# Another order of step -1 on four engines of a gated cross-attention kernel

## The chip, the cores and the metric

One core of a Trainium2 chip. Its engines are TensorE (PE), VectorE (DVE), ScalarE (ACT) and GpSimd (POOL), each with an instruction queue of its own, and SyncE (SP), which issues the DMAs. They are tied together by semaphores written out by hand. The metric is the device time of one execution, in microseconds.

## The reference

Sixteen batches of 112 rows of 512 channels (x) attend to 375 context rows of 256 channels. The last 16 context rows, the "extra keys", have projections and a normalisation of their own and a softmax of their own, whose result is added. A two-expert feed-forward follows.

```python
def _L0_xattn_ref(x, y, ...):
    y_dca = y[:, -DCA:, :]                       # DCA = 16
    y_main = y[:, :-DCA, :]
    kv_dca = (y_dca @ Wkv_dca + bkv_dca).reshape(b, DCA, 2, H, HD)    # H = 16, HD = 32
    k_dca = _ln(kv_dca[:, :, 0], kn_dca_w, kn_dca_b)
    v_dca = kv_dca[:, :, 1]
    q = _ln((x @ Wq + bq).reshape(b, s1, H, HD), qn_w, qn_b)
    kv = jnp.concatenate([y_main @ Wk + bk, y_main @ Wv + bv], axis=-1)
    ...
    k = _ln(kv[..., :HD], kn_w, kn_b)
    ctx = _attn(q, k, v) + DCA_WEIGHT * _attn(q, k_dca, v_dca)
    return ctx @ Wo + bo

x = x + jnp.tanh(g_xattn[0]) * _L0_xattn_ref(_layernorm(x, axis=-1), ctx_1024, ...)
x = x + jnp.tanh(g_ffn[0]) * _L0_ffn_ref(_layernorm(x, axis=-1), ...)
```

_ln normalises each head's 32 channels; _L0_ffn_ref sends each row through one of two experts.

## The kernel before

**Steps.** The attention runs over the 16 batches in a pipeline. A step has up to four parts: a projects the K2 and V tiles of batch b+1 and finishes its keys and queries; c does scores, exponentials and weighted sums of batch b; d mixes the output of batch b-1; e normalises x and projects K0, Q and K1 of batch b+2. Step -2 has only e (with batch 0), step -1 has a and e (batch 0's K2 and values, batch 1's K0, Q, K1), step 0 has a, c, e, and from step 1 on all four, twelve of them in a loop of six turns. Every engine runs the same list of steps with its own body; between(-1), between(0) and between(1) are pieces that it does ahead of step -1, 0 and 1.

**Keys and queries.** K0, K1, K2 are three tiles of a batch's keys (128, 128 and 112 rows), Q its queries. One tile goes: TensorE projects it in fp32 as hi and lo parts into a bank work; VectorE adds the bias (add_bias, t_kb), which frees the bank; ScalarE squares it (t_sq); VectorE takes the sum of each head (head_var, t_r, t_ve); ScalarE makes a guess of 1/sqrt (guess, t_lnv, t_y); GpSimd does affine: four small operations on 16 columns (t_newton, t_r), then three on 512 columns (t_ka, lines 994, 998, 1000); ScalarE copies it to fp16 twice (high, stack_k or stack_q); GpSimd writes the rest (low, line 1009); SyncE transposes the stack by DMA into kT or qT (turn, line 407). stack_k is shared: high of K1 waits until K0 is turned, high of K2 until K1 is, high of the next K0 until K2 is. TensorE's first product of a batch (tops, line 1152) waits for all four turned tiles and for kd_copied, GpSimd's copy of the batch's extra keys.

**Extra keys.** All 16 x 16 of them are done once, in two tiles of 128 (t = 0, 1), in step -1. dca_product projects keys into pkd and values into pvd; dca_take adds the bias to the keys (d_kb); dca_square, dca_variance, dca_guess and dca_norm are the normalisation, the last one nine VectorE operations: three on 16 columns, three products and sums on 512 (lines 542, 544, 546) and three copies into stack_d (550 to 552). dca_value copies the values (vd). dca_turn transposes stack_d on TensorE and dca_keep copies it to kdT. SyncE stores vd after vd_used and reloads it batch by batch.

**What else is in step -1.** The bias row: TensorE multiplies the value biases with Wo (pb, line 1241, value_row) and VectorE adds it to row bo (line 658, bias_row). hi and low split a weight matrix into its two parts (line 776 on ScalarE, 519 on VectorE); those of wo and wv lie here. gaps on GpSimd sets the constant columns of the value tiles; it waits for both value products, vd_ready. context_high and context_low split the context of the next batch but one (y_hi, y_lo), row_stats and row_center normalise its x.

**Orders.** All orders are written out by hand. In step -1 before the change VectorE does both tiles of extra keys whole (between(-1)) ahead of add_bias of K2; ScalarE does tile 0's square, value and guess, then high Q, tile 1's square, value and guess, hi of wo, square K2; both dca_keep stand around high of K1, late in the step, and high of K2 behind square of K0; GpSimd waits for vd_ready and does gaps ahead of low Q. TensorE does all four products of the extra keys, with the bias row's matmuls between the two tiles, ahead of K2.

SyncE's order in step -1 is: turn K0, turn Q, store of vd, turn K1, turn K2, first reload of vd, then load(2, 0), which fetches x and context of batch 2. That load waits for xb of batch 0 (line 1070, xb_ready), which GpSimd makes in between(0), behind affine Q of batch 1. Behind it stand the first expert weights (w_raw) and the turns of batch 1.

Of the kernel before, what the change touches and what calls it, by code (L numbers as in the profile page):

```python
# [229 lines left out]
def attend(nc, a, w, rows, norms, kdT, vd_dram, gates, identf, identh, x1_dram, ring, raw, first_in, late, mask,  # L230
           before):
    with ExitStack() as ctx:
# [140 lines left out]
        with nc.Block() as block:  # L373
# [116 lines left out]
            def _(dve):  # L490
# [148 lines left out]
                def body(st):  # L639
# [9 lines left out]
                    if st.c:  # L649
                        shifts(st.b, 1)  # L650
                    if st.e:
                        row_stats(m, st.parity)
                    if st.a:
                        head_var(n, "K2")
                    if is_step(st, -1):
                        dve.wait_ge(value_row, 1)
                        dve.wait_ge(loaded["bo"], 16)
                        nv.tensor_tensor(rows["bo"][:, :], pb[:, :], rows["bo"][:, :], ALU.add).then_inc(bias_row, 1)
                        low("wo")
# [83 lines left out]
                def between(b):  # L743
                    if b == -1:
                        center_row("bkd", bkd)
                        low("wv")
                        dca_take(0)
                        dca_variance(0)
                        dve.wait_ge(loaded["kd"], 32)
                        dca_norm(0)  # L750
                        dca_take(1)
                        dca_variance(1)
                        dca_norm(1)
# [12 lines left out]
            def _(act):  # L766
# [106 lines left out]
                def body(st):  # L873
# [4 lines left out]
                    if st.a:  # L878
                        high(n, "Q")
                    if is_step(st, -1):  # L880
                        dca_square(1)
                        dca_value(1)
                        dca_guess(1)
                        hi("wo")
                    if st.c:
                        exps(st.b, 0, (2,))
                    if st.a:
                        square(st, n, "K2")
                        values(st, "V0")
                    if st.d:  # L890
                        high_rows(st, "cT", c_hi, s["c_hi_ready"])
                    if st.a:
                        guess(n, "K2")
                        values(st, "V1")
# [12 lines left out]
                    if is_step(st, -1):  # L907
                        dca_keep(0)
                    if st.a:
                        high(n, "K1")  # L910
                    if is_step(st, -1):
                        dca_keep(1)
# [9 lines left out]
                    if st.a:  # L922
# [46 lines left out]
                def between(b):  # L969
                    if b == -1:  # L970
                        dca_square(0)
                        dca_value(0)
                        dca_guess(0)
# [4 lines left out]
            def _(pool):  # L978
# [39 lines left out]
                def body(st):  # L1018
# [5 lines left out]
                    if st.e:  # L1024
                        context_low(m, st.parity)
                    if st.a:
                        low(n, "K1")
                        affine(n, "K2")
                        if is_step(st, -1):
                            pool.wait_ge(kept, 2 * ND)  # L1030
# [42 lines left out]
                def between(b):  # L1073
                    if b == -1:
                        pool.wait_ge(vd_ready, ND)
                        gaps(0, consts)
                    elif b == 0:
# [20 lines left out]
            def _(pe):  # L1098
# [127 lines left out]
                def between(b):  # L1226
                    if b == -1:
# [3 lines left out]
                        for t in range(ND):  # L1231
                            if t:
                                pe.wait_ge(added, t)
                                pe.wait_ge(vd_used, t)
                            dca_product(pkd, "wkd", t).then_inc(kd_ready, 1)
                            dca_product(pvd, "wvd", t).then_inc(vd_ready, 1)
                            if t == 0:
                                pe.wait_ge(value_cols, 1)
                                pe.wait_ge(loaded["wo"], 16)
                                for k in range(KC):  # L1240
                                    last = nt.matmul(pb[:, :], bv_cols[:, k:k + 1].to_broadcast([P, P]),
                                                     raw_of["wo"][:, k, :], start=k == 0, stop=k == KC - 1)
                                last.then_inc(value_row, 1)
                        pe.wait_ge(lo_done["wv"], 1)
# [7 lines left out]
                def body(st):  # L1252
# [8 lines left out]
                    if is_step(st, -1):  # L1261
                        dca_turn(0)
# [549 lines left out]
```

## Time and profile before

| | us |
|---|---|
| median of 3 runs | 857.16 |
| lowest, highest | 856.15, 862.37 |
| profiled execution | 856.61 |
| its span | 854.9 |
| busy: PE, DVE, POOL, ACT | 761.9, 587.2, 489.4, 410.2 |

The profiled execution is one run with the profiler's records. Busy is the time in which an engine had an instruction in work; the span runs from the first instruction to the last. Step -1 lies between 34 and 81 us of the span, and the loop between about 130 and 560 us.

### The profile page before, as it was taken

The numbers are of one execution on the slowest core, as the hardware profiler recorded it, in microseconds if no ns is written. First come the engines' busy times: TensorE is split into PE (matmuls) and PEld (weight loads), VectorE is DVE, ScalarE is ACT, GpSimd is POOL, SyncE is SP. The second block draws the span as 40 slices with busy tenths as digits, with TensorE's granted clock in tenths as the row PEclk, the third lists the DMA queues.
The fourth block names the chain that finished last, engine by engine and source line by source line (L and its number), as shares of the span: only waits on it lengthen the run. The fifth ranks groups of instructions, "written<-read, shape, count | busy, mean of one in ns | idle before, by whom it ended". The sixth has DMA issues, their size and how long they took to land. (4 is left out here: it accounts for less than half of the span.)

```text
span 854.9 us, 16055 instructions
## 1 busy us (share of the span) xinstructions
PE 761.9 (89%) x4853; PEld 597.0 (70%) x4853; DVE 587.2 (69%) x1245; ACT 410.2 (48%) x834; POOL 489.4 (57%) x698
## 2 busy tenths in 40 slices
PE   1565898999999999999999999999775999999996
PEld 1343676777777777777777777777563787887885
DVE  7883576877877877877877867866268556565652
ACT  4335455656666666666567567543154122222221
POOL 1536787788788788788788888860042112322310
PEclk9877799999999999999999999988877899999999
DMA  6722733443343443443443443330073001101100
GB/s 191 200 73 50 152 80 70 94 104 74 90 105 71 93 103 69 97 97 71 101 91 73 106 86 76 81 79 13 6 259 127 13 26 38 50 19 45 51 25 25
DMA packets 149816, 69.96 MB, mean 82 GB/s; under 512 B 133678, under 2 KB 137774, under 8 KB 149776
## 3 DMA queue, kind: packets, MB, share of 16 engines
q1 hardware_dynamic: 147376, 62.11, 31.4%
q0 software_dynamic: 2400, 7.34, 2.5%
q8 instruction: 22, 0.36, 0.2%
q14 instruction: 18, 0.15, 0.0%
HBM read 29.82 MB, written 8.68 MB: 45 GB/s over the span
## 5 line engine op out<-in xcount | busy, mean ns | idle before, releaser
L608 DVE TENSOR_REDUCE peak<-top 112x24 f32<-112x384 f32 x256 | 130.4, 551 | 85.8 <-PE top L1152 85.7
L1183 PEld LDWEIGHTS pv_acc<-v,p 128*112 128x112 f32 (+1 forms) x1536 | 156.9, 179 | 18.9 <-issue 12.8
L1183 PE MATMUL pv_acc<-v,p 128*112 128x66 f32 (+2 forms) x1536 | 163.3, 264 | 5.4 <-DVE ctx_parts L625 3.1
L857 ACT ACTIVATE p<-score 128x448 f32<-128x448 f32 x192 | 96.9, 539 | 54.6 <-PE score L1169 50.9
L1489 POOL DMA_INDIRECT out<-x_tile,index x15 | 16.0, 1064 | 132.1 <-DVE x_tile L1570 132.1
L1709 PE MATMUL hidden<-up_split,xt_hi 128*128 (+1 forms) x240 | 79.5, 414 | 6.0 <-DVE down_split L1512 4.3
L1152 PE MATMUL top<-kT,qT 128*112 128x384 f16 x256 | 70.4, 349 | 9.1 <-DMA kT<-stack_k 6.0
L1725 PE MATMUL result<-down_split,h_hi 128*128 (+1 forms) x240 | 76.6, 400 | 1.1 <-DVE h_lo L1563 1.1
L1009 POOL TENSOR_TENSOR stack_k<-t_ka,stack_k 128x512 f16<-128x512 f32 (+1 forms) x48 | 55.9, 1164 | 36.0 <-ACT stack_k L826 36.0
L994 POOL TENSOR_TENSOR t_ka<-t_kb,t_r 128x512 f32<-128x512 f32 x64 | 67.2, 1049 | 5.0
L998 POOL TENSOR_TENSOR t_ka<-t_ka,row_kn_w 128x512 f32<-128x512 f32 (+1 forms) x48 | 66.4, 1383 | 3.8
L806 ACT ACTIVATE t_sq<-t_kb 128x512 f32<-128x512 f32 x64 | 40.2, 628 | 57.3 <-DVE t_kb L590 32.6
L1000 POOL TENSOR_TENSOR t_ka<-t_ka,row_kn_b 128x512 f32<-128x512 f32 (+1 forms) x48 | 61.4, 1278 | 3.8
L1169 PE MATMUL score<-qT,kT 128*128 128x112 f16 x768 | 61.6, 218 | 1.7 <-ACT p L857 1.1
L1169 PEld LDWEIGHTS score<-qT,kT 128*128 128x128 f16 x768 | 47.0, 105 | 22.5 <-issue 10.3
L1709 PEld LDWEIGHTS hidden<-up_split,xt_hi 128*128 128x128 f32 x240 | 45.8, 196 | 16.7 <-issue 6.8
L1665 ACT ACTIVATE up_and_gelu<-up_and_gelu,keep 128x512 f32<-128x512 f32 x30 | 21.7, 724 | 66.2 <-DVE up_and_gelu L1550 66.2
L598 DVE TENSOR_REDUCE t_r<-t_sq 128x16 f32<-128x512 f32 x64 | 43.4, 678 | 12.4 <-ACT t_sq L806 12.4
L1725 PEld LDWEIGHTS result<-down_split,h_hi 128*128 128x128 f32 x240 | 44.1, 188 | 10.8 <-issue 1.3
L1108 PE MATMUL work<-wv_hi,y_hi 128*128 128x512 f32 (+1 forms) x96 | 43.2, 451 | 8.3 <-DVE t_kb L590 8.3
L848 ACT ACTIVATE qT<-work 8x448 f16<-8x448 f32 x64 | 34.3, 536 | 31.3 <-PE work L1159 30.5
L1709 PE MATMUL hidden<-up_split,xt_lo 128*128 (+1 forms) x120 | 48.5, 405 | 0.0
(236 smaller groups left out, 1774.3 us busy)
## 6 DMA issues: line engine op xcount, KB each, us to landing
y_raw<-in_ctxT SPq DMA_DIRECT2D x16, 375.0 KB, 3.9
x_raw<-in_x SPq DMA_DIRECT2D x16, 224.0 KB, 3.3
x_scratch<-x SPq DMA_DIRECT2D x16, 224.0 KB, 3.3
w_raw<-in_W0aT SPq DMA_DIRECT2D x3, 512.0 KB, 6.8
w_more<-in_W0bT SPq DMA_DIRECT2D x3, 512.0 KB, 6.2
vd_scratch<-vd SPq DMA_DIRECT2D x1, 1056.0 KB, 5.0
v<-vd_scratch SPq DMA_DIRECT2D x16, 66.0 KB, 2.1
w_raw<-in_Wq SPq DMA_DIRECT2D x1, 1024.0 KB, 7.8
```

The source lines that it names most:

```text
L598: link(nv.tensor_reduce(r[0:m, :], heads(sq[0:m, :]), AX.X, ALU.add))
L608: nv.tensor_reduce(peak[:, g % 2, 0:W // SEG, h], top[h % 2][0:T, 0:W].rearrange("t (s k) -> t s k", k=SEG), AX.X, ALU.max)\
L857: ns.activation(p[g % 2][k][:, :], score[(3 * g + k) % 2][:, 0:G * T], ACT.Exp, scale=SCALE).then_inc(s["exp_ready"], 1)
L994: ng.tensor_tensor(heads(ka[0:m, :]), heads(kbs[k][0:m, :]), r.unsqueeze(2).to_broadcast([m, H, HD]), ALU.mult)\
L998: link(ng.tensor_tensor(heads(ka[0:m, :]), heads(ka[0:m, :]), norms[kind + "_w"][0:m, :].unsqueeze(1).to_broadcast([m, H, HD]), ALU.mult))
L1000: ng.tensor_tensor(heads(ka[0:m, :]), heads(ka[0:m, :]), norms[kind + "_b"][0:m, :].unsqueeze(1).to_broadcast([m, H, HD]), ALU.add)\
L1009: ng.tensor_tensor(stacks[tile][0:m, :, at:at + HD], heads(ka[0:m, :]), stacks[tile][0:m, :, 0:HD], ALU.subtract).then_inc(s["low_ready"], 1)
L1152: nt.matmul(top[h % 2][0:T, 0:W], qT[par][:, G * g + h, :], kT[par][:, G * g + h, :], start=True, stop=True).then_inc(s["top_ready"], 1)
L1169: last = nt.matmul(score[(3 * g + k) % 2][:, h * T:(h + 1) * T], kT[st.parity][:, G * g + h, one(k, P)], qT[st.parity][:, G * g + h, :], s ...
L1183: last = nt.matmul(pv[0:T, h * VW:h * VW + width], p[g % 2][k][0:USED[k], cols], v[st.parity][0:USED[k], G * g + h, :], start=k == 2, stop ...
L1709: last = nt.matmul(hidden[j][:, :], (x_hi, x_lo)[x][:, k, :], pick(ups, e, y, k * F + j * HALF, HALF), start=m == 0, stop=m == len(parts) - 1)
L1725: last = nt.matmul(result[:, :], (h_hi, h_lo)[x][:, f, :], pick(downs, e, y, f * C, C), start=m == 0, stop=m == len(parts) - 1)
```

## The change

No operation is added or taken away. The order of step -1 changes on four engines; SyncE's stays.

- TensorE: after the first tile's two products it does K2's projection, then the second tile's two products, V0, dca_turn(0), V1, V2, the bias row's matmuls, dca_turn(1).
- VectorE: dca_take(0) ahead of low wv; after dca_variance(0) comes add_bias of K2, then dca_norm(0), dca_take(1), row_stats, dca_variance(1), head_var K2, dca_norm(1), and the bias row and low wo as before.
- ScalarE: high Q ahead of dca_guess(0); then square K2, dca_value(1), V0, high K1, dca_square(1), dca_guess(1), guess K2, dca_keep(0), V1, xn, V2, y_hi and row guess as before, hi wo, high K2, dca_keep(1).
- GpSimd: low Q and affine K1 ahead of the wait for vd_ready and of gaps; then low K1, affine K2, context_low, low K2, and after the wait for the kept copies the copy of the extra keys.

```diff
@@ VectorE, body
+                    if is_step(st, -1):
+                        dve.wait_ge(loaded["kd"], 32)
+                        dca_norm(0)
+                        dca_take(1)
                     if st.e:
                         row_stats(m, st.parity)
+                    if is_step(st, -1):
+                        dca_variance(1)
                     if st.a:
                         head_var(n, "K2")
                     if is_step(st, -1):
+                        dca_norm(1)
                         dve.wait_ge(value_row, 1)
@@ VectorE, between(-1)
                         center_row("bkd", bkd)
+                        dca_take(0)
                         low("wv")
-                        dca_take(0)
                         dca_variance(0)
-                        dve.wait_ge(loaded["kd"], 32)
-                        dca_norm(0)
-                        dca_take(1)
-                        dca_variance(1)
-                        dca_norm(1)
@@ ScalarE, body
-                    if st.a:
+                    if st.a and not is_step(st, -1):
                         high(n, "Q")
+                    if st.c:
+                        exps(st.b, 0, (2,))
+                    if st.a:
+                        square(st, n, "K2")
                     if is_step(st, -1):
+                        dca_value(1)
+                    if st.a:
+                        values(st, "V0")
+                    if is_step(st, -1):
+                        high(n, "K1")
                         dca_square(1)
-                        dca_value(1)
                         dca_guess(1)
-                        hi("wo")
...
                     if st.a:
                         guess(n, "K2")
+                    if is_step(st, -1):
+                        dca_keep(0)
+                    if st.a:
                         values(st, "V1")
...
                     if is_step(st, -1):
-                        dca_keep(0)
-                    if st.a:
+                        hi("wo")
+                        high(n, "K2")
+                        dca_keep(1)
+                    elif st.a:
                         high(n, "K1")
-                    if is_step(st, -1):
-                        dca_keep(1)
...
-                    if st.a:
+                    if st.a and not is_step(st, -1):
                         high(n, "K2")
@@ ScalarE, between(-1)
                         dca_square(0)
                         dca_value(0)
+                        high(0, "Q")
                         dca_guess(0)
@@ GpSimd, body
                         low(n, "Q")
                         affine(n, "K1")
-                    if st.e:
-                        context_low(m, st.parity)
-                    if st.a:
+                    if is_step(st, -1):
+                        pool.wait_ge(vd_ready, ND)
+                        gaps(0, consts)
                         low(n, "K1")
                         affine(n, "K2")
-                        if is_step(st, -1):
-                            pool.wait_ge(kept, 2 * ND)
+                        context_low(m, st.parity)
+                        low(n, "K2")
+                        pool.wait_ge(kept, 2 * ND)
+                        ng.tensor_copy(kT[npar][:, :, MAIN:W],
+                                       kdT[:, :, one(n, DCA)]).then_inc(s["kd_copied"], 1)
...
@@ TensorE, body
                     if st.a:
                         project(st, "K2")
                     if is_step(st, -1):
+                        pe.wait_ge(added, 1)
+                        pe.wait_ge(vd_used, 1)
+                        dca_product(pkd, "wkd", 1).then_inc(kd_ready, 1)
+                        dca_product(pvd, "wvd", 1).then_inc(vd_ready, 1)
+                        pe.wait_ge(lo_done["wv"], 1)
+                    if st.c:
+                        scores(st, 0, (2,))
+                    if st.a:
+                        project(st, "V0")
+                    if is_step(st, -1):
                         dca_turn(0)
...
                     if is_step(st, -1):
+                        pe.wait_ge(value_cols, 1)
+                        pe.wait_ge(loaded["wo"], 16)
+                        for k in range(KC):
+                            last = nt.matmul(pb[:, :], bv_cols[:, k:k + 1].to_broadcast([P, P]),
+                                             raw_of["wo"][:, k, :], start=k == 0, stop=k == KC - 1)
+                        last.then_inc(value_row, 1)
                         dca_turn(1)
```

The corresponding lines leave between(-1) of TensorE and of GpSimd.

## Rows read from the trace of the kernel before

**Rows 1.** Timeline, ScalarE: start us, us, engine, line, operation, out<-in, count (idle before, releaser)

```profile
171.41 0.71 ACT L832 ACTIVATE xn<-x_raw,x_neg 112x512 f32<-112x512 f32 x1
...
526.15 0.71 ACT L832 ACTIVATE xn<-x_raw,x_neg 112x512 f32<-112x512 f32 x1
```

**Rows 2.** Timeline, VectorE, step 1

```profile
129.87 0.69 DVE L759 TENSOR_REDUCE mean<-wg 112x1 f32<-112x512 f32 x1 [2.62 <-POOL wg L1090]
```

**Rows 3.** Timeline, ScalarE, steps -1 and 0

```profile
51.51 1.90 ACT L776 ACTIVATE wo_hi<-raw_wo 128x2048 fp32r<-128x2048 f32 x1
...
65.91 1.92 ACT L794 ACTIVATE kdT<-top 128x1024 f16<-128x1024 f16 x2
67.72 0.63 ACT L826 ACTIVATE stack_k<-t_ka 128x512 f16<-128x512 f32 x1
...
105.92 0.63 ACT L826 ACTIVATE stack_k<-t_ka 128x512 f16<-128x512 f32 x1 [1.14 <-DMA kT<-stack_k]
```

**Rows 4.** Timeline, SyncE's queue, issues in step 0

```profile
95.40 6.97 SPq L407 DMA_TRANSPOSE kT<-stack_k  x1
```

**Rows 5.** Waits of SyncE's queue, 30 to 110 us: total, times, longest

```profile
SPq L90 <- POOL xb L1070: 13.1, 1, 13.1
```

**Rows 6.** Timeline, GpSimd, steps -1 and 0

```profile
54.25 1.59 POOL L1000 TENSOR_TENSOR t_ka<-t_ka,row_kn_b 128x512 f32<-128x512 f32 x1
65.76 1.77 POOL L1015 TENSOR_TENSOR y_lo<-y_raw,y_hi 128x750 fp32r<-128x750 f32 x1 [9.92 <-ACT y_hi L841]
...
75.39 1.16 POOL L1009 TENSOR_TENSOR stack_k<-t_ka,stack_k 112x512 f16<-112x512 f32 x1 [0.40 <-ACT stack_k L826]
76.62 0.21 POOL L989 TENSOR_TENSOR t_newton<-t_y 128x16 f32<-128x16 f32 x1
...
82.28 1.16 POOL L1009 TENSOR_TENSOR stack_k<-t_ka,stack_k 128x512 f16<-128x512 f32 x1 [0.74 <-ACT stack_k L826]
85.19 0.21 POOL L989 TENSOR_TENSOR t_newton<-t_y 112x16 f32<-112x16 f32 x1 [1.75 <-ACT t_y L813]
...
91.20 1.29 POOL L1070 TENSOR_TENSOR xb<-x_raw,row_bo 112x512 f32<-112x512 f32 x1
```

**Rows 7.** Timeline, TensorE, step -1 to the first product of step 0

```profile
37.02 3.59 PE L1241 MATMUL pv_acc<-raw_wo,bv_cols 128*128 128x512 f32 x8
43.72 0.77 PE L1198 MATMUL score<-wkd_hi,yd_hi 128*128 128x512 f32 x1 [3.10 <-ACT vd L788]
...
59.28 0.80 PE L1108 MATMUL work<-wv_hi,y_hi 128*128 128x512 f32 x1 [7.45 <-DVE t_kb L590]
...
80.93 0.86 PE L1152 MATMUL top<-kT,qT 128*112 128x384 f16 x2 [5.99 <-DMA kT<-stack_k]
```

**Rows 8.** Busy time by stretch: length, then PE, PEld, DVE, ACT, POOL (count), PEclk, DMA, GB/s

```profile
59.30:80.90 21.60, 12.52 (x50) 9.20 (x51) 8.42 (x17) 12.12 (x23) 12.75 (x18) 0.74 0.26 49
...
43.70:46.40 2.70, 2.68 (x6) 2.16 (x7) 1.92 (x7) 1.47 (x4) 0.00 (x0) 0.50 0.00 0
...
59.30:63.30 4.00, 4.00 (x10) 3.02 (x11) 3.89 (x9) 2.57 (x6) 0.00 (x0) 0.50 0.00 0
...
80.90:90.50 9.60, 8.61 (x28) 5.46 (x29) 6.96 (x13) 3.03 (x8) 6.64 (x10) 0.50 0.00 0
```

**Rows 9.** Timeline, VectorE, step -1

```profile
39.64 2.17 DVE L519 TENSOR_TENSOR wv_lo<-raw_wv,wv_hi 128x1024 fp32r<-128x1024 f32 x1
...
45.24 0.69 DVE L542 TENSOR_TENSOR d_kn<-d_kb,d_r 128x512 f32<-128x512 f32 x1
...
53.07 1.65 DVE L542 TENSOR_TENSOR d_kn<-d_kb,d_r 128x512 f32<-128x512 f32 x1
...
61.61 2.28 DVE L519 TENSOR_TENSOR wo_lo<-raw_wo,wo_hi 128x2048 fp32r<-128x2048 f32 x1
...
71.77 0.68 DVE L590 TENSOR_TENSOR t_kb<-work,row_bk 128x512 f32<-128x512 f32 x1
...
73.22 0.69 DVE L598 TENSOR_REDUCE t_r<-t_sq 128x16 f32<-128x512 f32 x1 [0.77 <-ACT t_sq L806]
```

More of the change, by code:

```diff
@@ L877, in body @@
                         exps(st.b, 0, (0, 1))
-                    if st.a:
+                    if st.a and not is_step(st, -1):
                         high(n, "Q")
-                    if is_step(st, -1):
-                        dca_square(1)
-                        dca_value(1)
-                        dca_guess(1)
-                        hi("wo")
                     if st.c:
@@ L888, in body @@
                         square(st, n, "K2")
+                    if is_step(st, -1):
+                        dca_value(1)
+                    if st.a:
                         values(st, "V0")
+                    if is_step(st, -1):
+                        high(n, "K1")
+                        dca_square(1)
+                        dca_guess(1)
                     if st.d:
@@ L1023, in body @@
                         affine(n, "K1")
-                    if st.e:
-                        context_low(m, st.parity)
-                    if st.a:
+                    if is_step(st, -1):
+                        pool.wait_ge(vd_ready, ND)
+                        gaps(0, consts)
                         low(n, "K1")
                         affine(n, "K2")
-                        if is_step(st, -1):
-                            pool.wait_ge(kept, 2 * ND)
+                        context_low(m, st.parity)
[3 more added lines that the diff above has]
+                                       kdT[:, :, one(n, DCA)]).then_inc(s["kd_copied"], 1)
+                    elif st.e:
+                        context_low(m, st.parity)
+                    if st.a and not is_step(st, -1):
+                        low(n, "K1")
+                        affine(n, "K2")
                         ng.tensor_copy(kT[npar][:, :, MAIN:W],
@@ L1073, in between @@
                 def between(b):
[L1074 to L1077, printed above, removed]
+                    if b == 0:
                         pool.wait_ge(lo_done["wv"], 1)
@@ L1230, in between @@
                         pe.wait_ge(lo_done["wvd"], 1)
[L1231 to L1244, printed above, removed]
+                        dca_product(pkd, "wkd", 0).then_inc(kd_ready, 1)
+                        dca_product(pvd, "wvd", 0).then_inc(vd_ready, 1)
                     elif b == 0:
@@ L1261, in body @@
                     if is_step(st, -1):
-                        dca_turn(0)
+                        pe.wait_ge(added, 1)
[3 more added lines that the diff above has]
+                        pe.wait_ge(lo_done["wv"], 1)
                     if st.c:
@@ L1266, in body @@
                         project(st, "V0")
+                    if is_step(st, -1):
+                        dca_turn(0)
                     if st.d:
```

## The prediction

> **What bounds the kernel now.** I first asked where a stage this early can show at the end. The chain that ended last is followed back only to 621 us, so it says nothing of the start. The attention loop in front of it is rigid: the centring of x on ScalarE comes at 171.41 us and, eleven steps on, at 526.15 us, 32.25 us a step [rows 1]. A time won ahead of the loop is therefore kept, if it is won on the thing that starts the loop. So the question is what held the last wait before it.
>
> Read back from the loop. In step 1 VectorE stands 2.62 us for a GpSimd subtraction, wg [rows 2], and GpSimd comes to it with hardly a pause from step 0, where ScalarE's high of K1 waits for a transposing DMA [rows 3]. That DMA was issued at 95.40 us, behind the loads of x, y and the first expert weights [rows 4]. SyncE issues those behind one wait of 13.1 us for xb, the residual that GpSimd makes last in its chain: affine of batch 1's Q from 85.19 us, gate times row, xb from 91.20 to 92.49 us [rows 5, 6]. **The end of xb, 92.49 us, is the number to move.** Everything after it hangs on it rigidly; what TensorE gains in step -1 counts only if it moves xb.
>
> Ahead of xb stand two chains. One is TensorE's first product of step 0, at 80.93 us after 5.99 us for K2's transposed keys [rows 7], then VectorE's maxima, head variance of Q, guess, affine Q. The other is GpSimd's affine of batch 1's K0 (from 76.62 us), low K0 (82.28 us), affine Q [rows 6]. Both start late for one reason: VectorE did both normalisations of the extra keys before add_bias of K2. TensorE stood 7.45 us for that bias [rows 7], ScalarE got to high of K1 at 67.72 us [rows 3], and K2's affine could follow only then. In the last 21.60 us before the first product TensorE is busy 12.52 us, at a mean granted clock of 0.74 [rows 8]: holes, not work, are the bound.
>
> **The change, part by part.** No operation is added or removed; the DMAs are those of before and SyncE's order stays. So the cost is in the order alone, and I lay it out as a schedule by the trace's durations.
>
> *Until 44 us.* dca_take(0) goes ahead of low wv, 39.64 instead of after 41.81 us [rows 9]. wv_lo waited for GpSimd until 40.7 anyway and ends at 41.8 still. ScalarE's dca_value(0) so ends at about 41.5 and the second products start there, 43.72 in rows 7: 2.2 us won. high Q goes ahead of dca_guess(0); low Q on GpSimd then runs 42.1 to 43.3 and the small variance of tile 0 has to wait it out, so the guess ends at 43.9 us. K2's product (6 matmuls) lies in the gap of TensorE at 37 us at no cost, and its bias is added at 43.3 to 44.0 us.
>
> *dca_norm(0).* Where GpSimd is idle, a 128x512 product of it takes 0.69 us; beside GpSimd's affine of K1 the same line took 1.65 us [rows 9], and GpSimd's own last add, 1.27 us where nothing is beside it, 1.59 us [rows 6]. Its three large operations and three copies took 4.29 us alone in tile 0 and 7.0 us beside the affine in tile 1. Now tile 0 gets affine K1 beside it, so I take 7.0: 43.9 to 51.0 us (4.3 and 7.9 are the bounds, the latter if the last subtraction also waits for low K1). This is the price of moving K2's bias ahead. The Trainium skill, "SBUF — State Buffer", section "Who interferes with whom", says that a VectorE operation with two inputs in SBUF and a GpSimd operation that reads SBUF lock each other out for a whole instruction, and who starts first decides; the trace agrees, with 1.65 against 0.69 us. Without that rule norm(0) would be 2.7 us shorter, and the rule speaks against this change.
>
> TensorE meanwhile does V0 and then waits for stacked until 51.0 us: dca_turn(0) to 52.9, V1, V2 to about 56.7, the bias row's matmuls (3.59 us [rows 7]) to 60.3 us. high K1 is issued on ScalarE as soon as affine K1 is done, about 49.1 us, 18.6 us earlier than in rows 3, and low K1 and its transpose are done near 55.7: off the path.
>
> *Affine K2.* After norm(0): take(1), row_stats, variance(1) and K2's head variance on VectorE, 3.4 us by their durations; ScalarE's guess K2 ends at 54.9 and affine K2 starts on GpSimd at 55.0 us. It is 4.9 us alone. norm(1) starts beside it at 54.4. Letting them alternate instruction by instruction, as in the 1.65 and 1.59 us rows, GpSimd is held some 1.7 us: affine K2 ends at 61.6, norm(1) at 60.5 us. Bounds: 60.0 with no loss, 62.5.
>
> *The port at 61 us.* ScalarE, after guess K2: dca_keep(0) (1.92 us [rows 3]), V1, xn, V2, y_hi, row guess, hi wo (1.90 us [rows 3]), done at 61.15 us. VectorE ends the bias row at 61.1, so low wo (2.28 us alone [rows 9]) asks for its operands at 61.2 us, while GpSimd is in the last add of affine K2. It gets its turn at 61.6 and holds GpSimd to 63.7. context_low (1.77 us [rows 6]) then ends at 65.4, low K2 at 66.6 us. That costs 2.1 us against the other order, which I treat as a rival.
>
> *K2's keys, step 0's first product.* From low K2 (75.39 to 76.55 us, rows 6) to the product at 80.93 were 4.4 us; 66.6 + 4.4 = 71.0 us. The kept copies are done at 64.6, so kd_copied is behind low K2 only. The queries end at 71.3, so the product starts at 71.4: 9.5 us earlier, and the 5.99 us idle in rows 7 is nearly gone.
>
> *xb.* This is where the 9.5 us shrinks. TensorE stands from 62.2 for y_lo (65.4) and does K0 of batch 1 at the low clock (granted 0.50, six matmuls in 2.7 us, as from 43.70 us in rows 8), to 68.3 us. Bias, square, reduction (in the trace the reduction starts 1.45 us after the bias, 71.77 to 73.22, and takes 0.69 [rows 9]), variance and guess: affine K0 at 71.2 us instead of 76.62. From there 5.66 us to low K0 (76.62 to 82.28 [rows 6]), 1.16 for it, 0.1; the guess for Q is ready before that, so affine Q starts at 78.1 us without the 1.75 us pause of before; then 7.30 us to the end of xb (85.19 to 92.49 [rows 6]): 71.2 + 5.66 + 1.16 + 0.1 + 7.3 = **85.4 us, 7.1 us earlier than 92.49**.
>
> **Sum.** The profiled execution took 856.61 us, a span of 854.9 and 1.7 around it, 0.55 below the median of 857.16. 856.6 - 7.1 = **849.5 us**, 0.83% less. Within this case the 0.9 us on norm(0) and some tenths in hand-overs make 848.7 to 851.
>
> **Rivals.**
> *GpSimd first at 61 us.* If affine K2 ends before low wo asks (0.4 us of margin decide), context_low runs 61.6 to 63.4, low wo waits, TensorE starts K0 at 63.5, and x_lo behind low wo sets add_bias K0 at 66.1: xb comes at 83.2, 9.3 us earlier, 847.3 us (846 to 848.2). For it: V1 and V2 late by half a microsecond would do it. Against: by the durations VectorE asks first. By the rule of the Trainium skill named above either is possible, since it lets the order decide.
> *TensorE does not get its clock back.* It stands from 47.1 to 51.1 us. After the gap of 3.10 us it was granted 0.50, the 1.2 GHz level, for 2.7 us, after that of 7.45 us for 4.0 us [rows 8], and then the higher one. If it stays low, V2 ends 1.5 us later and the bias row's matmuls take 7.2 us instead of 3.59, value_row comes at 65.4 us, dca_turn(1) and K0 behind it at 70.7: 2.4 us later, 851.9 us (851 to 854). For: from 80.90 us, with pauses between its products, it had 0.50 for 9.6 us [rows 8]. Against: this stretch is turns, V1 and V2 without a pause, like the two that were back within 4.0 us.
> *No lock between the two engines of consequence.* norm(0) at 4.3 and affine K2 at 4.9: 12 us gained, 844.5. The 1.65 us row is against it.
> *Slower.* The loop is entered with its engines in other positions to each other (the first product gains 9.5, xb 7.1 us), and could settle into a pattern with a longer step, at the place where GpSimd's affine and VectorE's variances take turns. It decides from 0.6 us a step (12 steps x 0.6 = 7.2 us); with 1.2 us it gives 864. Against it: the step is 32.25 us throughout rows 1, although in rows 1 and 2 the first steps were irregular, so the loop pulls itself straight.
>
> **How the numbers follow.** Forecast 0.47; GpSimd first 0.28; clock 0.13; no lock 0.06; slower 0.06. 846.0 to 852.5 holds all of the forecast, nearly all of the second, and half of the clock case: 0.8. About 1% (8.6 us) is what a measurement of this kernel tells from no change. Faster by more: most of GpSimd first (0.22), no lock (0.06), a little of the forecast (0.02): 0.30. Slower by more: 0.04. Within: 0.66.
>
> **What would show it.** In the changed profile: the second products of the extra keys start near 41.5 us; VectorE's dca_norm(0) has operations of 1.1 to 1.7 us; stack_d is turned at about 51 us behind a wait of some 4 us; ScalarE's high K1 at 49 us; low wo with more than 2.3 us and y_lo at 65.4 us (or y_lo at 63.4: the first rival); first product of step 0 at 71.4; xb ends at 85.4; the loop's step still 32.25 us. I am wrong if xb does not set SyncE's loads, or if 92.49 minus its new end isn't the difference of the spans.

## The result, and the profile after

The changed kernel takes 848.79 us in the median of six executions (847.57 to 852.87), the one before 857.19 us. The ratio is 0.9884, 95% interval 0.9858 to 0.9911: 1.2% less. The two medians by themselves are 8.4 us apart, 1.0%. Measured again, beside the kernels of the experiments, the ratio was 0.9868 (0.9827 to 0.991). The forecast was 849.5 us with a range of 846.0 to 852.5. The profiled execution took 847.88 us, its span is 846.1 us against 854.9.

The timeline of ScalarE shows that the loop is entered 10.1 us earlier and keeps its step: (516.12 - 161.34) / 11 = 32.25 us, as in [rows 1].

```profile
161.34 0.71 ACT L834 ACTIVATE xn<-x_raw,x_neg 112x512 f32<-112x512 f32 x1
...
516.12 0.71 ACT L834 ACTIVATE xn<-x_raw,x_neg 112x512 f32<-112x512 f32 x1
```

TensorE's timeline in step -1 is to be held against [rows 7]. The second tile of extra keys starts at 41.31 instead of 43.72 us. The 7.45 us for K2's bias are gone; in their place stand 3.28 us for dca_norm(0), and V2 no longer waits for anybody. The first product of step 0 starts at 70.30 instead of 80.93 us, after 1.63 us of waiting instead of 5.99.

```profile
41.31 0.47 PE L1211 MATMUL score<-wkd_hi,yd_hi 128*128 128x512 f32 x1 [3.07 <-ACT vd L790]
...
50.53 1.89 PE L1221 MATMUL top<-identh,stack_d 128*128 128x128 f16 x16 [3.28 <-DVE stack_d L552]
...
56.87 3.59 PE L1284 MATMUL pv_acc<-raw_wo,bv_cols 128*128 128x512 f32 x8
...
62.99 0.47 PE L1121 MATMUL work<-wk_hi,y_hi 128*128 128x512 f32 x1 [1.25 <-issue]
...
70.30 0.50 PE L1165 MATMUL top<-kT,qT 128*112 128x384 f16 x2 [1.63 <-DMA kT<-stack_k]
```

VectorE's timeline shows dca_norm(0) beside GpSimd's affine K1. Rows of 1.42, 1.66 and 1.37 us stand where 0.69, 0.69 and 0.43 would be without company, as the 1.65 in [rows 9]; the nine operations take 6.9 us, from 43.55 to 50.48 (7.0 was forecast). At 61.11 us low wo asks for its operands, and its row is 3.93 us long instead of the 2.28 of [rows 9].

```profile
44.91 1.42 DVE L544 TENSOR_TENSOR d_kn<-d_kn,kd_w 128x512 f32<-128x512 f32 x1
46.36 1.66 DVE L546 TENSOR_TENSOR d_kn<-d_kn,kd_b 128x512 f32<-128x512 f32 x1
48.06 1.37 DVE L550 CAST stack_d<-d_kn 128x512 f16<-128x512 f32 x1
...
61.11 3.93 DVE L519 TENSOR_TENSOR wo_lo<-raw_wo,wo_hi 128x2048 fp32r<-128x2048 f32 x1
```

GpSimd's timeline has the other side. The small operations of affine K2, 0.21 us in [rows 6], are up to 0.66 us long beside dca_norm(1). Its last add ends at 61.15 us, and y_lo (context_low) begins at 61.12, a hundredth after low wo asked: **GpSimd had its turn first**, y_lo ends at 62.90, low wo follows, and low K2, asked for at 62.85, takes 3.22 us because it waits for that. Batch 1's affine K0 starts at 68.41 (76.62 before), Q's at 75.32 (85.19), and xb runs from 81.35 to 82.62 us (91.20 to 92.49).

```profile
54.39 0.66 POOL L997 TENSOR_TENSOR t_newton<-t_y 112x16 f32<-112x16 f32 x1 [2.54 <-ACT t_y L815]
...
59.88 1.27 POOL L1008 TENSOR_TENSOR t_ka<-t_ka,row_kn_b 112x512 f32<-112x512 f32 x1
61.12 1.78 POOL L1023 TENSOR_TENSOR y_lo<-y_raw,y_hi 128x750 fp32r<-128x750 f32 x1
62.85 3.22 POOL L1017 TENSOR_TENSOR stack_k<-t_ka,stack_k 112x512 f16<-112x512 f32 x1
...
68.41 0.21 POOL L997 TENSOR_TENSOR t_newton<-t_y 128x16 f32<-128x16 f32 x1 [1.89 <-ACT t_y L815]
...
75.32 0.21 POOL L997 TENSOR_TENSOR t_newton<-t_y 112x16 f32<-112x16 f32 x1
...
81.35 1.27 POOL L1086 TENSOR_TENSOR xb<-x_raw,row_bo 112x512 f32<-112x512 f32 x1
```

ScalarE does high K1 at 49.17 us instead of 67.72 [rows 3], and SyncE's queue issues the turn of batch 1's K0 at 85.53 us instead of 95.40 [rows 4], still behind a wait for xb that is now 13.7 us long [rows 5].

```profile
49.17 0.63 ACT L828 ACTIVATE stack_k<-t_ka 128x512 f16<-128x512 f32 x1 [1.28 <-POOL t_ka L1008]
```

```profile
85.53 6.67 SPq L407 DMA_TRANSPOSE kT<-stack_k  x1
```

```profile
SPq L90 <- POOL xb L1086: 13.7, 1, 13.7
```

By stretches (columns as in [rows 8]) TensorE is busy 18.76 us in the 25.10 us after 34.20. Its clock was at 0.50, the 1.2 GHz level, for the 5.2 us of dca_turn(0), V1 and the start of V2, and at 1.00 from 62.9 us on, through K0's product and the queries.

```profile
34.20:59.30 25.10, 18.76 (x70) 13.67 (x69) 22.21 (x39) 13.91 (x29) 19.46 (x27) 0.80 0.43 104
...
50.50:55.70 5.20, 5.17 (x24) 4.36 (x25) 4.92 (x15) 2.95 (x7) 2.50 (x4) 0.50 0.53 101
62.90:70.30 7.40, 4.68 (x19) 3.10 (x19) 5.43 (x9) 3.39 (x7) 5.14 (x7) 1.00 0.38 72
```

**Where the 8.8 us of the span come from.** Executions differ before step -1 begins, by the landing of the first weights. So I count from the first product of the extra keys, A (34.20 us before the change), and by three more marks that every profile has. The columns are differences of start times in the timelines: A; A to the start of xb; xb to xn of loop step 3 (161.34 us above); then to xn of the last step; from there to the end.

| kernel (profiled execution) | A | A to xb | xb to loop | loop | rest | span |
|---|---|---|---|---|---|---|
| before | 34.20 | 57.00 | 80.21 | 354.74 | 328.75 | 854.9 |
| changed | 33.85 | 47.50 | 79.99 | 354.78 | 329.98 | 846.1 |
| changed_again | 36.33 | 47.49 | 78.78 | 355.01 | 327.69 | 845.3 |

**Step -1 gives 9.5 us** and nothing else of the kernel moved by design. The 0.35 us in A and the 1.2 us that the experts' part gave back lie in the spread of executions: the same kernel has 2.5 us more in A and 2.3 us less in the rest in its second profile. The stretch from xb to the loop is not rigid either: 79.99 and 78.78 us in the two profiles of one kernel.

### The profile page after: what moved, and what is told of

It reads as the page before. It is cut to its first block and busy times, and to the rows that moved or that the text cites. A ratio compares the mean times of both kernels' runs of the same rounds, so it can differ in the third digit from the quotient of the medians.

```text
span 846.1 us, 16056 instructions
## 1 busy us (share of the span) xinstructions
PE 755.7 (89%) x4853; PEld 592.5 (70%) x4853; DVE 587.2 (69%) x1245; ACT 410.7 (49%) x834; POOL 494.8 (58%) x698
## 5 line engine op out<-in xcount | busy, mean ns | idle before, releaser
L1017 POOL TENSOR_TENSOR stack_k<-t_ka,stack_k 128x512 f16<-128x512 f32 (+1 forms) x48 | 57.9, 1207 | 35.0 <-ACT stack_k L828 34.9
L1738 PE MATMUL result<-down_split,h_lo 128*128 (+1 forms) x120 | 47.4, 395 | 0.0
```

Source lines behind the costliest of these rows:

```text
L1017: ng.tensor_tensor(stacks[tile][0:m, :, at:at + HD], heads(ka[0:m, :]), stacks[tile][0:m, :, 0:HD], ALU.subtract).then_inc(s["low_ready"], 1)
L1738: last = nt.matmul(result[:, :], (h_hi, h_lo)[x][:, f, :], pick(downs, e, y, f * C, C), start=m == 0, stop=m == len(parts) - 1)
```

## The experiments

All are the changed kernel with the edit shown. "A to xb" is the mark of step -1 from the table; kernels that differ only in SyncE's order behind it agree in it to 0.1 us (47.49 to 47.58), while the medians carry the spread of A and of the rest. Ratios are against the kernel before, measured beside each run. The kernel before had medians of 858.92 to 861.34 us there, so times of different experiments are compared by their ratios.

**changed_again**, no edit.

> The changed kernel once more, for two questions. My theory: the place at 61 us is a tie between VectorE's low wo and GpSimd's context_low (61.11 and 61.12 us in the first profile), so it may fall out either way. If GpSimd is first again, xb ends at 82.6 us of the span and the step after the loop's first has xn at 161.3 us; if VectorE is first, y_lo ends near 65 instead of 62.9 us and xb 1.5 to 2.2 us later. Second: from the loop's start to the end the first profile gave back 1.2 of 10.0 us, between 624 and 663 us. If that is the experts' start being different from execution to execution, it differs here again with xn at the same place; if it belongs to the change, it is 1.2 us again. Time 847.5 to 850 us. Rival: the step order decides nothing there and both come out as before.

849.22 us, ratio 0.9868 (0.9827 to 0.991). GpSimd was first again: low wo asks at 63.08 with a row of 4.43 us, y_lo starts at 63.60. A to xb is 47.49, as in the first profile, to 0.01 us. The loss of 1.2 us behind the loop did not come back. So half a microsecond of waiting did not bring low wo its turn. Up to xb the step repeated to 0.01 us, and what varied lay before and behind it.

```profile
63.08 4.43 DVE L519 TENSOR_TENSOR wo_lo<-raw_wo,wo_hi 128x2048 fp32r<-128x2048 f32 x1
63.60 1.77 POOL L1023 TENSOR_TENSOR y_lo<-y_raw,y_hi 128x750 fp32r<-128x750 f32 x1
65.32 3.21 POOL L1017 TENSOR_TENSOR stack_k<-t_ka,stack_k 112x512 f16<-112x512 f32 x1
...
83.82 1.29 POOL L1086 TENSOR_TENSOR xb<-x_raw,row_bo 112x512 f32<-112x512 f32 x1
```

**low_wo_first**

```diff
                         affine(n, "K2")
+                        pool.wait_ge(lo_done["wo"], 1)
                         context_low(m, st.parity)
```

> The changed kernel, with GpSimd's context_low held until low wo is done, so that VectorE has the shared operands first, the case that the prediction called likeliest. By the prediction's working: y_lo ends at 65.0 instead of 62.9 us, TensorE's K0 of batch 1 starts 2.1 us later and at the low clock (+1.2 us), xb ends 2.2 to 3.0 us later (84.8 to 85.6 us), the time rises by as much, to about 850.5 us. Rival, that the first product of step 0 (tops) is what sets the time: low K2 ends at about 66.2 us, as it does now (66.07), so the first product stays near 70.3 us and the time stays.

852.26 us, ratio 0.9914 (0.9886 to 0.9942); A to xb 50.32, 2.8 us more than in the changed kernel. y_lo ends at 65.95 us of a span in which A is 0.8 us later, TensorE's K0 follows 4.75 us of standing and has a granted clock of 0.50 (0.77 us for its first matmul instead of 0.47). Low K2 is where it was, A + 31.3 against A + 29.0 for its start and A + 32.4 against 32.2 for its end, and the first product comes 1.6 us later. This is the case that the prediction called likeliest, measured: 6.7 us won against 57.00, where 7.1 had been worked out. The median is 6.9 us under that of the kernel before, measured beside it.

```profile
64.18 1.77 POOL L1023 TENSOR_TENSOR y_lo<-y_raw,y_hi 128x750 fp32r<-128x750 f32 x1 [2.23 <-DVE wo_lo L519]
65.91 1.16 POOL L1017 TENSOR_TENSOR stack_k<-t_ka,stack_k 112x512 f16<-112x512 f32 x1
71.98 0.22 POOL L997 TENSOR_TENSOR t_newton<-t_y 128x16 f32<-128x16 f32 x1 [4.45 <-ACT t_y L815]
```

**bias_behind_norm**

```diff
-                    if st.a:
+                    if st.a and not is_step(st, -1):
                         add_bias(st, n, "K2")
...
                         dca_norm(0)
+                        add_bias(st, n, "K2")
                         dca_take(1)
```

> The changed kernel with one part undone, the one that its title names: add_bias of K2 stands behind dca_norm(0) again. My theory: ScalarE's square K2 then waits until 50.5 us and holds dca_value(1), V0 and high K1 behind it, so dca_square(1) comes 2 to 3 us later, and with it the variances, guess K2, affine K2 and xb: xb 2.5 to 3.5 us later (85 to 86 us), time about 851 us. Rival: ScalarE and GpSimd have holes there (0.8 to 2.5 us each), so that the bias's place costs nothing, xb stays within 0.5 us and the gain comes from the other moves.

851.07 us, ratio 0.9896 (0.985 to 0.9941); A to xb 50.36, 2.9 us more. The first theory holds: square K2, dca_value(1), V0 and high K1 queue on ScalarE, high K1 starts at 54.22 us of a span with A at 35.44 (A + 18.8 against A + 15.3). The bias's place is worth 2.9 of the 9.5 us, through ScalarE's queue and not through TensorE's bank: TensorE stands 3.27 us for stack_d there, 3.28 in the changed kernel, and for nothing else between the second products and dca_turn(0).

**affine_k1_behind_norm**

```diff
                         low(n, "Q")
+                        if is_step(st, -1):
+                            pool.wait_ge(stacked, 1)
                         affine(n, "K1")
```

> The changed kernel, with GpSimd's affine K1 held until dca_norm(0) is done, so that the two no longer take turns at the operands. If the exclusive turns make norm(0) long, its nine operations go back from 6.9 to about 4.3 us and it ends near 47.9 instead of 50.5 us. If the price of that lock is what bounds xb, xb comes up to 2.6 us earlier. My theory is that it doesn't: affine K1, gaps and low K1 then follow one another from 48 to 55 us and affine K2 starts at 54.5 to 55 us as it does now, so xb moves by under 0.7 us either way, with a chance of later.

851.7 us, ratio 0.9891 (0.985 to 0.9932). dca_norm(0) is as short as expected: its cast is 0.43 us long, and it ends 5.0 us after the start of K2's bias instead of 7.6. But A to xb is 50.67, 3.2 us more, where I had under 0.7. High K1 can start only at 53.49, and dca_square(1) stands behind it on ScalarE, so the second tile's variance came later, not earlier. I had followed GpSimd's queue and missed ScalarE's.

```profile
46.88 0.43 DVE L550 CAST stack_d<-d_kn 128x512 f16<-128x512 f32 x1
```

```profile
53.49 0.63 ACT L828 ACTIVATE stack_k<-t_ka 128x512 f16<-128x512 f32 x1 [5.07 <-POOL t_ka L1008]
```

**k1_free_of_square**, the last edit and:

```diff
-                        high(n, "K1")
                         dca_square(1)
                         dca_guess(1)
+                    if st.a and is_step(st, -1):
+                        high(n, "K1")
```

> As affine_k1_behind_norm, which came out 3.1 us late against my under 0.7, with one more move: ScalarE does dca_square(1) and dca_guess(1) ahead of high K1. My new theory: there the late affine K1 held high K1 (53.5 us) and dca_square(1) behind it, not the lock. With the square free, variance(1) follows norm(0) at once and guess K2 comes 2.5 us earlier, then affine K2 waits only for low K1 (55.8 us after K2's bias at 43.4): from K2's bias to xb 39 to 40 us instead of 41.6, against 38.5 in the changed kernel. Rival: GpSimd's own queue (affine K1, gaps, low K1, affine K2 in a row) is as late as before, and it stays at 41.6.

850.67 us, ratio 0.991 (0.9874 to 0.9947). From K2's bias (43.19) to xb (82.65) 39.5 us, in the range I gave; A to xb 48.48. So the miss of the last run is explained, by 2.2 of its 3.2 us. What is left, 1.0 us more than in the changed kernel, is GpSimd's own row, affine K2 directly behind low K1 (56.04 us, with no pause before it). dca_norm(0) was 2.6 us shorter and nothing came of it in either of the two orders tried; that no other order would win it back is not shown.

```profile
54.38 1.58 POOL L1018 TENSOR_TENSOR stack_k<-t_ka,stack_k 128x512 f16<-128x512 f32 x1
56.04 0.54 POOL L998 TENSOR_TENSOR t_newton<-t_y 112x16 f32<-112x16 f32 x1
```

**k1_high_late**

```diff
-                        high(n, "K1")
                         dca_square(1)
                         dca_guess(1)
...
                     if is_step(st, -1):
+                        high(n, "K1")
                         hi("wo")
                         high(n, "K2")
```

> The changed kernel with one part undone: ScalarE's high K1 stands behind both value copies, xn, y_hi and the row guess again, as before the change, all else as changed. My theory: this is the part that carries most. Low K1 comes only at about 60 us, GpSimd's affine K2 behind it at 61 instead of 54.4 us, and xb 4.5 to 6 us later: from K2's bias to xb 43 to 44.5 us, time 853 to 855 us. Rival: the early bias and early norm carry it, ScalarE's order costs under 1.5 us.

854.98 us, ratio 0.9951 (0.9926 to 0.9976); A to xb 54.53, 7.0 us more (I had 4.5 to 6). GpSimd stands 8.87 us for high K1. My sum lacked TensorE, which then stands 7.61 us for y_lo and has a granted clock of 0.50 for K0's product. **High K1 early, ahead of the value copies, xn and y_hi, carries 7.0 of the 9.5 us.** Its place against dca_square(1) is not what counts: in k1_free_of_square it stood behind that one, and 1.0 us was lost in all. With K2's bias late 2.9 us are lost too; the parts lie in one chain, so they don't add up.

```profile
59.72 1.16 POOL L1017 TENSOR_TENSOR stack_k<-t_ka,stack_k 128x512 f16<-128x512 f32 x1 [8.87 <-ACT stack_k L828]
60.96 0.21 POOL L997 TENSOR_TENSOR t_newton<-t_y 112x16 f32<-112x16 f32 x1
```

**pause_before_xb** and **pause_before_affine_k2**

```diff
+                def pause():
+                    for j in range(4):
+                        ng.memset(idle_tile[:, :], 0.0).then_inc(idled, 1)
+                        pool.wait_ge(idled, j + 1)
...
                         pool.wait_ge(bo_ready, 1)
+                        pause()
                         residual(0, 0)
...  the other kernel:
                         low(n, "K1")
+                        pause()
                         affine(n, "K2")
```

> The changed kernel, with four writes of 128x512 into a tile that nobody reads on GpSimd ahead of batch 0's xb, some 2.1 to 2.6 us. If the end of xb sets the loop's start, as the prediction has it, the loop's xn (161.34 us) and the time move by the whole pause: 163.5 to 164 us, time +2.1 to +2.6. Rival: if the first product of step 0 (TensorE) sets it, the pause lies beside a pause of SyncE only and costs nothing.

> The same four writes, but ahead of affine K2, where GpSimd stands still for 2.54 us anyway (51.9 to 54.4 us). By the schedule they lie in the hole and cost 0 to 0.5 us in xb and in the time. If GpSimd's total work were what bounds step -1, they would cost their length.

The same 2.3 us of GpSimd (the second kernel is called the hole kernel below): ahead of xb they move A to xb by 2.4 us (49.87), in the hole by nothing (47.48). The medians are 851.38 and 848.48 us, 2.9 apart, ratios 0.9877 (0.9847 to 0.9908) and 0.9865 (0.983 to 0.99), which overlap. The two kernels agree in TensorE's first product of step 0 (A + 36.43 and A + 36.40), yet high K1 of batch 1 starts at A + 64.17 and A + 61.34, and wg of step 1 at A + 86.76 and A + 83.93, 2.8 us apart in both. So xb sets the loop and the first product does not.

Against the changed kernel the pause seems to cost only 1.85 us at high K1 (A + 62.30 there), because that kernel loses about a microsecond behind xb at a second meeting of VectorE and GpSimd. A small VectorE operation in the variance of batch 1's K2 (t_ve, 112x16) asks just behind the start of a GpSimd product and takes 1.16 us; in the hole kernel it asks just ahead of it and takes 0.17 us. ScalarE's guess waits for t_ve and has the value copies behind it, TensorE waits for these, and it goes on at A + 55.87 and A + 54.65. Both profiles of the changed kernel have the long form (1.16 and 1.21 us); the pause ahead of xb and the four kernels below have the short one (0.17 to 0.20 us). What brings t_ve forward in the hole kernel is 0.25 us in the landing of x; no edit aimed at it.

```profile
83.76 2.27 POOL L1068 MEMSET idle_tile<- 128x512 f32 x4
86.11 1.28 POOL L1092 TENSOR_TENSOR xb<-x_raw,row_bo 112x512 f32<-112x512 f32 x1
```

From the changed kernel's timelines, then from those of pause_before_affine_k2:

```profile
87.31 1.26 POOL L1006 TENSOR_TENSOR t_ka<-t_ka,row_kn_w 128x512 f32<-128x512 f32 x1
87.44 1.16 DVE L599 TENSOR_SCALAR t_ve<-t_r 112x16 f32<-112x16 f32 x1
```

```profile
89.60 0.17 DVE L600 TENSOR_SCALAR t_ve<-t_r 112x16 f32<-112x16 f32 x1
89.69 1.26 POOL L1007 TENSOR_TENSOR t_ka<-t_ka,row_kn_w 128x512 f32<-128x512 f32 x1
```

The pause itself, ahead of affine K2:

```profile
54.31 2.30 POOL L1069 MEMSET idle_tile<- 128x512 f32 x4
56.79 0.66 POOL L998 TENSOR_TENSOR t_newton<-t_y 112x16 f32<-112x16 f32 x1 [0.18 <-ACT t_y L816]
```

**weights_behind_turns** and **k0_turn_first** (SyncE; the turns are left out of body's list in step 0)

```diff
                         dca_values(1, 1)
+                        turn(1, 1, "K0")
+                        turn(1, 1, "Q")
                         for name in ("wk", "wq"):
...  the other kernel has K0's turn here instead:
                         dca_values(0, 0)
+                        turn(1, 1, "K0")
                         load(2, 0)
```

> The changed kernel with SyncE's order in step 0 changed: batch 1's K0 and Q are turned ahead of the first expert weights (1.5 MB). My theory: K0's turned keys land 4 to 5 instead of 10.5 us after their issue, high K1 of batch 1 comes at 90 to 91 instead of about 96.1 us, GpSimd's affine K2 starts after context_low at 94.5 instead of 98.1 us; what remains bound to the load of x keeps part back. Loop's xn 1.5 to 3.5 us earlier than 161.34, time lower by the same, 845 to 847 us. Rival: xb's load of x alone sets the loop, and the time stays.

> As the last one, and the turn of batch 1's K0 also ahead of the load that waits for xb (its stack is ready at 75.2 us, it is issued at 85.5 us). K0's keys land near 80 us, high K1 of batch 1 is then bound by affine K1 (89.9 us) as in the last one, so it gives no more than that one within 0.5 us. If it does give more, the turn's landing was still the bound there.

846.5 us, ratio 0.9829 (0.9808 to 0.9851), and 849.88 us, ratio 0.9869 (0.9831 to 0.9906). In the profiles high K1 of batch 1 starts at A + 59.86 and A + 61.04 against 62.30: 2.4 us earlier, not the 5 to 6 I gave, and about 1 us of that is the short t_ve, for the hole kernel has A + 61.34 without any change on SyncE. The row tells why it is so little: in the changed kernel high K1 waits for no DMA. It stands behind two exponentials that wait 3.01 us for TensorE's scores, so K0's turn was no longer the last to come, unlike in [rows 3]. The two lie close: with a short t_ve and SyncE's order as it was, high K1 waits for the turn again, 0.15 us in the hole kernel and 0.57 with the pause ahead of xb.

```profile
95.28 0.98 ACT L859 ACTIVATE p<-score 128x448 f32<-128x448 f32 x2 [3.01 <-PE score L1182]
96.15 0.63 ACT L828 ACTIVATE stack_k<-t_ka 128x512 f16<-128x512 f32 x1
```

**earlier_xb**, and **earlier_xb_weights** with the turns ahead of the weights as well

```diff
@@ GpSimd, step -1, behind the copy of the extra keys; it leaves between(0)
+                        pool.wait_ge(bias_row, 1)
+                        pool.wait_ge(tanhs, 1)
+                        ng.tensor_tensor(rows["bo"][:, :], rows["bo"][:, :], gates[:, 0:1].to_broadcast([P, C]),
+                                         ALU.mult).then_inc(bo_ready, 1)
@@ VectorE, step -1: low_rows(st, "xT", ...) behind add_bias(st, m, "K0")
```

> The changed kernel with two moves that only pull xb forward. GpSimd multiplies row bo with the gate (1.04 us) in its pause of 1.9 us ahead of batch 1's affine K0 instead of ahead of xb; VectorE adds K0's bias of batch 1 ahead of x_lo (0.54 us). If xb is the bound, the time from K2's bias to the start of xb falls from 38.5 us by 1.6 to 36.9 us, the loop starts as much earlier and the time falls by 1.6 us, to about 847 us. TensorE's first product of step 0 does not move or comes up to 0.3 us later; if that were the bound, the time would stay or rise.

> Both moves of the run before, and batch 1's K0 and Q turned ahead of the expert weights, which alone took 2 us off the medians of the same call. If the two lie one behind the other on one chain, their gains add: 3.5 us under the changed kernel, 844.5 to 846 us. If the weights' order hides what xb gives (a context_low or y load that is late then), it is no better than the weights' order alone, 846.5 us.

849.3 us, ratio 0.9883 (0.9846 to 0.9921), and 850.9 us, ratio 0.9898 (0.9862 to 0.9934). From K2's bias to xb it is 37.07 us, 36.9 was expected; A to xb is 46.10 and 46.18, 1.4 and 1.3 us less than in the changed kernel, and high K1 of batch 1 comes at A + 60.14 in the first, 2.2 us earlier than in the changed kernel and 1.2 us earlier than in the hole kernel, which has the short t_ve as well. The medians don't show it. With the weights' order added, high K1 is at A + 59.78, no better than with that order alone (59.86), so the two don't add. In the combined kernel's profile the loop starts 80.31 us after xb, against 76.30 us in the one with the weights' order alone; what decides this was not settled. None of these four is shown to beat the changed kernel. The nearest is weights_behind_turns: its four executions (845.83 to 847.60 us) lie just under those of the hole kernel beside it (847.63 to 854.08), but its interval overlaps those of the hole kernel and of changed_again, and the combined kernel, which has the same order in it, did not repeat it.

## Why the prediction was right, and where it was not

**That xb is the number to move: right.** The pause ahead of xb and the same pause in the hole tell it apart from the first product and from GpSimd's total work. The first product of step 0 gained 10.3 us from A and xb 9.5; the loop gained 9.7 in the first profile and 10.9 in the second. "Everything after it hangs on it rigidly" was too strong: with the same code behind xb, the stretch from xb to the loop took 79.99, 78.78 and 77.61 us (both profiles of the changed kernel, and the hole kernel). By the prediction's own sign, the new end of xb is 9.87 us earlier and the span 8.8 us shorter; the difference is mostly the 1.2 us of the rest.

**The schedule up to 61 us: right.** Forecast and measured, the latter 0.35 us early as A was: second products 41.5 and 41.31, end of dca_norm(0) 51.0 and 50.48, high K1 49.1 and 49.17, affine K2's start 55.0 and 54.39, its end 61.6 and 61.15.

**The port at 61 us: wrong, and the step that failed.** "VectorE asks first" was the likeliest case, by a margin of 0.4 us. Low wo does ask first, by 0.01 and 0.52 us in the two profiles of the changed kernel and by 0.24 to 0.74 us in seven of the experiments, and y_lo gets its turn in all nine (1.77 us, unhindered, while low wo's row is 3.93 to 4.65 us long). What I took for a rule, that the one who waits has the next turn, does not cover this. y_lo needs nothing of affine K2, whose last add was still in work when low wo asked; its row begins 0.03 us before the add's end in the first profile (61.12 against 59.88 + 1.27). Inside the affine, where each operation needs the one before it, VectorE does get in between. But the dependence can't be the whole rule: low K2 stands behind y_lo just so, needs nothing of it and asks 0.05 us before its end, and there low wo does get its turn, in all nine (low K2 is 3.21 or 3.22 us long instead of 1.16). In k0_turn_first and earlier_xb_weights y_lo asked first, by 0.04 and 0.16 us, and had its turn. Who is next when one of the two already waits stays open.

The rival of GpSimd first, with 9.3 us at xb and a chance of 0.28, is what happened: 9.5 us. Its time, 847.3 us, is that of the profile, 847.88 us, within 0.6. The forecast case, forced in low_wo_first, gave 6.7 us for 7.1 forecast and 852.26 us. The Trainium skill ("SBUF — State Buffer", "Who interferes with whom") has the two engines exclude each other for a whole instruction and lets the order of issue decide who blocks; it doesn't say who is next when one already waits. The runs agree with the exclusion (the rows of 1.42 to 4.43 us above). That the one who asked first goes first did not hold for low wo in nine profiles.

**That the median is near the forecast all the same** is partly luck: 848.79 is 1.5 us over the rival's 847.3 and 0.7 under the forecast's 849.5. The profiled execution is among the short ones of the kernel; others are up to 5.0 us longer. They left no trace, so where they lose it is not shown; in the two profiles A and the rest differ, by 2.5 and 2.3 us.

**The lock as a price: sized right, its weight overrated.** I held that the 2.7 us on dca_norm(0) speak against the change. The length is there, but taking it away (affine_k1_behind_norm and k1_free_of_square) did not bring xb forward in either order.

**The clock rival** was nearer than I wrote: behind 3.28 us of standing TensorE had 0.50 for the 5.2 us of dca_turn(0), V1 and part of V2, longer than the 4.0 us I leaned on, and got its clock back right before the bias row's matmuls (3.59 us long). Had it not, they would have taken 7.2 us by the prediction's estimate.

**The slower case**: no sign of it, the loop's step is 32.25 us in all profiles within 0.06.

## What to carry to other kernels

In a hand-ordered prologue, first find the one signal by which the steady loop is started, and count only what reaches it: here the first matmul gained 10.3 us and that signal 9.5. Then lay out each engine's queue with its durations; that gave the starts up to the meeting at 61 us to half a microsecond. Two misses (3.2 us in affine_k1_behind_norm, 1.0 in k1_high_late) were a queue left out, ScalarE's and TensorE's, and a third (2.4 instead of 5 to 6 us in weights_behind_turns) was a wait that no longer came last. Where the schedule has two engines asking for the same thing within half a microsecond, force both orders before building on either: 2.8 us hung on it at xb, and about 1 us on the meeting behind it. And compare an experiment with one that has the same meetings, not only with the kernel it was made from.

## What the runs showed of the hardware that was not expected

- VectorE and GpSimd held each other up in operations of VectorE with a single input, and in small ones: a fp32 to fp16 cast of 128x512 took 1.37 us beside GpSimd's add and 0.43 alone, a multiply-add of 112x16 (t_ve) 1.16 us behind the start of GpSimd's product and 0.17 alone, and GpSimd's operations on 112x16 took 0.66 instead of 0.21 us beside VectorE's products of 128x512.
- An operation that already waits is not sure of the next turn: VectorE's low wo was passed over in nine profiles, after up to 0.74 us of waiting, between two GpSimd operations that don't need each other (affine K2's last add and y_lo). At the next such place (y_lo and low K2) it had its turn in all nine.
- Executions of one kernel differ by 5.3 us (the changed kernel) and by 9.0 us (the kernel before, beside the last experiments). Over the profiles of all kernels A lies between 33.85 and 36.33 us and the rest, from the last loop step's xn to the end, between 327.7 and 332.7 us, while the attention loop between them is constant to 0.7 us.
- In step 1 the changed kernel's two profiles differ in TensorE's wait for VectorE's ctxn, which stands behind wg: 3.15 and 1.55 us. The wait ends at A + 89.72 and A + 89.78; after the longer one the clock was granted at 0.71 over 5 us, after the shorter one at 1.00 (the rows below), and TensorE's next products of queries and keys (line 1165) come at A + 95.35 and A + 94.11. These are the 1.2 us between the two in the column "xb to loop". The first row is from the changed kernel, the second from changed_again.

```profile
125.00:130.00 5.00, 4.98 (x17) 3.50 (x18) 3.01 (x10) 3.79 (x9) 3.18 (x3) 0.71 0.38 72
```

```profile
127.50:132.50 5.00, 4.95 (x30) 3.80 (x30) 3.63 (x12) 4.37 (x10) 3.25 (x4) 1.00 0.39 73
```
